# Probabilities of eight heads transposed in five 128-column blocks and weighted by a block matrix of values

**Trace summary.** One profiled execution on the slowest core, in us unless ns is written; L12 is line 12 of the kernel. 1 busy time (PEld: TensorE's weight loads), 2 busy tenths in 40 slices (PEclk: granted clock), 3 DMA queues, 4 the chain that ended last, 5 costly groups with the idle time before them and its releaser, 6 DMA issues.

```text
span 519.9 us, 8591 instructions
## 1 busy us (share of the span) xinstructions
PE 467.5 (90%) x2906; PEld 371.9 (72%) x2906; DVE 332.2 (64%) x729; ACT 184.0 (35%) x275; POOL 111.2 (21%) x177
## 2 busy tenths in 40 slices
PE   4898989989998999899899989998978986799990
PEld 3667768877986898698789868986966673465560
DVE  1976585387568757865885687487655533277774
ACT  2232354343524632643444255325413421112110
POOL 3024201040123012102401030130053005122225
PEclk9999999998999999999999999999979987699996
DMA  8801000010002000100100010000000001111100
GB/s 291 280 1 42 14 28 1 1 46 18 0 22 62 0 21 0 61 0 20 35 26 0 20 61 0 20 8 13 0 20 22 1 21 50 33 59 41 41 0 20
DMA packets 13545, 18.18 MB, mean 35 GB/s; under 512 B 2570, under 2 KB 9235, under 8 KB 13396
## 3 DMA queue, kind: packets, MB, share of 16 engines
q1 hardware_dynamic: 12562, 16.02, 9.3%
q10 hardware_dynamic: 578, 1.10, 0.7%
q0 software_dynamic: 384, 0.79, 0.6%
HBM read 13.44 MB, written 4.72 MB: 35 GB/s over the span
## 4 chain that ended last, share of the span: by engine, by line
PE 67%; issue 8%; ACT 6%; DVE 4%; POOL 2%; DMA 1%; DVEq 0%; POOLq 0%; ACTq 0%
PE psum_a L322 15%; PE psum_b L322 12%; PE psum_features L322 8%; PE psum_c L322 7%; PE psum_probs_t L483 5%; PE psum_scores L322 4%; PE psum_features L1461 4%; ACT phi L710 2%; PE psum_features L434 2%; ACT phi L713 2%; PE psum_scores L1461 2%; PE psum_a L1487 1%; PE psum_b L1487 1%; PE psum_b L450 1%; ACT x2T L691 1%
## 5 line engine op out<-in xcount | busy, mean ns | idle before, releaser
L322 PE MATMUL psum_b<-vcur,prT 77*128 77x96 f32 x512 | 66.4, 273 | 0.0
L322 PEld LDWEIGHTS psum_b<-vcur,prT 77*128 77x128 f32 x512 | 62.6, 192 | 2.7 <-ACT prT L691 2.3
L691 ACT ACTIVATE prT<-psum_probs_t 77x512 f32<-77x512 f32 x64 | 37.9, 592 | 64.2 <-PE psum_probs_t L483 63.6
L845 DVE TENSOR_REDUCE fmax<-psum_features 128x16 f32<-128x1024 f32 x32 | 39.1, 1222 | 6.9 <-PE psum_features L322 6.7
L322 PE MATMUL psum_features<-projbd,qk 64*128 64x256 f32 x256 | 36.3, 402 | 6.6 <-DVE phi L858 4.7
L483 PE MATMUL psum_probs_t<-cst,pr 128*77 128x128 f32 x256 | 39.8, 278 | 0.6 <-ACT pr L717 0.6
L858 DVE TENSOR_TENSOR phi<-psum_features,shift 128x1024 f32<-128x1024 f32 x32 | 39.2, 1224 | 1.1
L322 PEld LDWEIGHTS psum_a<-va,phi 128*128 128x128 f32 x256 | 31.6, 191 | 11.1 <-issue 10.5
L710 ACT ACTIVATE phi<-phi 128x1024 f32<-128x1024 f32 x32 | 33.5, 1048 | 11.9 <-DVE phi L858 11.9
L322 PE MATMUL psum_a<-va,phi 128*128 128x96 f32 x256 | 34.8, 279 | 3.1 <-ACT phi L713 3.1
L322 PE MATMUL psum_features<-xT,weights 128*128 128x256 f32 x128 | 32.7, 402 | 5.1 <-DMA weights<-in_w_aq 5.1
(11 more groups left out here) (209 smaller groups left out, 857.4 us busy)
## 6 DMA issues: line engine op xcount, KB each, us to landing
w<-in_w_units SPq DMA_DIRECT2D x9, 256.0 KB, 2.6
xT<-in_xT SPq DMA_DIRECT2D x8, 256.0 KB, 2.7
xrow<-in_x SPq DMA_DIRECT2D x8, 256.0 KB, 3.0
x_rows<-x SPq DMA_DIRECT2D x8, 256.0 KB, 2.1
out<-x SPq DMA_DIRECT2D x8, 256.0 KB, 2.1
w_units<-in_w_units SPq DMA_DIRECT2D x1, 1152.0 KB
cst<-in_cst ACTq DMA_DIRECT2D x1, 845.0 KB, 6.7
ctxT<-in_ctxT SPq DMA_DIRECT2D x1, 616.0 KB, 9.5
```

What stands on the lines that cost most here:

```text
L322: return nc.tensor.matmul(o, l, r, start=start, stop=stop)
L691: return nc.scalar.activation(o, i, ACT.Copy, scale=s)
L845: nc.vector.tensor_reduce(fmax[:, u, :], PX[:].rearrange("p (h m) -> p h m", m=M), AX_X, ALU.max).then_inc(f_max, 1)
```

**Old kernel.**

- median of 3 runs: 521.38 us (521.25 to 524.15)
- the profiled execution's own time: 521.82 us
- its span in the profile: 519.9 us
- mean granted TensorE clock: 0.961 of full speed

**Task.**

```python
q = proj(query, Wq, bq, Lq)          # [8, 16, 256, 16], then rotary
k = proj(key, Wk, bk, Lk)            # [8, 16, 77, 16], then rotary
v = proj(value, Wv, bv, Lk)
scores = einsum('bhqd,bhkd->bhqk', q, k) * scale
attn = softmax(scores, axis=-1)
out = einsum('bhqk,bhkd->bhqd', attn, v)
out = out.transpose(0, 2, 1, 3).reshape(B, Lq, DIM)
return out @ Wo.T + bo
```

**Patch.** A unit's probabilities are kept in 640 columns (616 and 24 zeros) and transposed in five blocks of 128 columns, regardless of where heads begin. The 20 blocks of a batch go through the PSUM bank in five groups of four; prT holds all 20. Each block is multiplied by a matrix vbd that has the values of the heads in it at their rows and columns and zeros elsewhere, 136 columns wide for the first block and 68 for the others, and the five products are accumulated in PSUM. The zeros and the column of ones of vbd are loaded once; the values of each batch are put in place by 12 DMAs issued by SyncE, from vx, which now lies in the memory of the prepared expert weights. TensorE's and ScalarE's lists of a step are rearranged accordingly, and on VectorE the last score unit goes ahead of the first division.

```diff
+KC = 5
+HALF = DC * 4 * LK
+GROUPS = 2 * TT * KC // 4
+BLOCK_HEAD = (0, 1, 3, 4, 4)
+BLOCK_WIDE = (8 * DV,) + (4 * DV,) * (KC - 1)
+BLOCK_AT = tuple(sum(BLOCK_WIDE[:i]) for i in range(KC))
+VALUES = sum(BLOCK_WIDE)
...
+def value_pieces():
+    pieces = []
+    for h in range(8):
+        at = h * LK
+        while at < (h + 1) * LK:
+            i = at // P
+            n = min((h + 1) * LK, (i + 1) * P) - at
+            pieces.append((h, at % P, BLOCK_AT[i] + (h - BLOCK_HEAD[i]) * DV, at - h * LK, n))
+            at += n
+    return pieces
+
+PIECES = value_pieces()
...
-        vx = sb("vx", [LK, B, H, DV])
-        vcur = sb("vcur", [LK, PADDED])
+        vbd = sb("vbd", [P, DC, VALUES])
-        pr = sb("pr", [P, 4, 8 * LK])
-        prT = sb("prT", [LK, 2, 4, P])
+        pr = sb("pr", [P, 4, KC * P])
+        prT = sb("prT", [P, 4 * KC, P])
...
+        vx = flat(D_.w3c, "n d")[0:LK, 0:B * D].rearrange("k (b c h e) -> k b c h e", b=B, c=DC, h=8)
...
# SyncE
+            def place_values(b):
+                after(sp, av_mm, 4, b - 1, 4)
+                for h, row, at, key, n in PIECES:
+                    values = vx[key:key + n, b, :, h, :] if isinstance(b, int) else \
+                        vx[key:key + n, bass.ds(b, 1), :, h, :].rearrange("k b c e -> k (b c) e")
+                    sp.dma_start(vbd[row:row + n, :, at:at + DK], values).then_inc(vbd_in, 16)
...
             def step(a, b, c):
+                if b is not None:
+                    if isinstance(b, int) and b == 0:
+                        sp.wait_ge(L["vbd"], 16)
+                        sp.wait_ge(pre_act, 1)
+                    if isinstance(b, int) and b == 1:
+                        sp.wait_ge(pre_act, VALUE_EVENTS)
+                    place_values(b)
                 if a is not None and not (isinstance(a, int) and a == B - 1):
                     load_x(a + 1)
...
# TensorE
-            def probs_T(b, u, s):
...
-                for j in range(4):
-                    k = 4 * s + j
-                    last = nc.tensor.transpose(PT[0:LK, j * P:(j + 1) * P], pr[:, u, k * LK:(k + 1) * LK], ident)
+            def probs_T(b, g):
+                if g < 4:
+                    after(pe, s_exp, 4, b, g + 1)
...
+                for j in range(4):
+                    n = 4 * g + j
+                    last = nc.tensor.transpose(PT[:, j * P:(j + 1) * P], pr[:, n // KC, n % KC * P:(n % KC + 1) * P], ident)
                 last.then_inc(pt_mm, 1)
-            def weigh_values(b, u, s):
...
-                for j in range(4):
-                    h = 8 * (u % 2) + 4 * s + j
-                    last = mm(PB[:, h * DV:h * DV + WIDE], prT[:, s, j, :], vcur[:, h * DV:h * DV + WIDE])
+            def weigh_values(b, u):
+                c = u % 2
+                after(pe, pt_out, GROUPS, b, u + 2)
+                if u == 0:
+                    after(pe, vbd_in, 16 * len(PIECES), b, 16 * len(PIECES))
...
+                for i in range(KC):
+                    o = (8 * c + BLOCK_HEAD[i]) * DV
+                    last = mm(PB[:, o:o + BLOCK_WIDE[i]], prT[:, KC * u + i, :],
+                              vbd[:, c, BLOCK_AT[i]:BLOCK_AT[i] + BLOCK_WIDE[i]], i == 0, i == KC - 1)
                 last.then_inc(av_mm, 1)
...
# TensorE's step: where the five groups and four units now stand
                 if A:
                     kv(a, 1)
                 if Bb:
-                    probs_T(b, 0, 0)
+                    probs_T(b, 0)
                     scores(b, 1)
...
                 if A:
                     kv(a, 3)
                 if Bb:
-                    probs_T(b, 1, 1)
-                    weigh_values(b, 1, 0)
+                    probs_T(b, 1)
+                    scores(b, 2)
+                    weigh_values(b, 0)
                 if A:
                     features_T(a, 0)
                 if Bb:
-                    weigh_values(b, 1, 1)
-                    probs_T(b, 2, 0)
-                if Bb:
+                    probs_T(b, 2)
                     scores(b, 3)
-                    probs_T(b, 2, 1)
-                    weigh_values(b, 2, 0)
+                    weigh_values(b, 1)
...
                 if Bb:
-                    weigh_values(b, 2, 1)
-                    probs_T(b, 3, 0)
+                    probs_T(b, 3)
...
                 if A:
                     features_T(a, 1)
                 if Bb:
-                    probs_T(b, 3, 1)
-                    weigh_values(b, 3, 0)
+                    probs_T(b, 4)
+                    weigh_values(b, 2)
# (weigh_values(b, 3) follows early in the next step)
...
# ScalarE
-            def pt(b, n):
...
+            def pt(b, g):
+                after(act, pt_mm, GROUPS, b, g + 1)
+                after(act, av_mm, 4, b - 1, (4 * g + 3) // KC + 1)
+                cp(prT[:, 4 * g:4 * g + 4].rearrange("p n q -> p (n q)"), PT[:]).then_inc(pt_out, 1)
...
                 elif Bb:
+                    act.wait_ge(vbd_in, 16 * len(PIECES) * B)
                     D_.prep_scalar(act, 0)
                     D_.prep_scalar(act, 1)
...
+            act.dma_start(vbd[:], g["vbd"]).then_inc(L["vbd"], 16)
             act.dma_start(cst[:, C_COSK:C_END], g["cst"][:, C_COSK:C_END]).then_inc(L["tables"], 16)
...
# VectorE
                 if Bb:
-                    norm_b(b, 0)
                     s_maximum(b, 3)
                     s_subtract(b, 3)
+                    norm_b(b, 0)
...
+            nc.vector.memset(pr[:, :, HALF:], 0.0).then_inc(pads, 1)
...
# GpSimd
-                    after(pool, av_mm, 8, b - 1, 8)
-                    gp.tensor_copy(vcur[:, 0:H * DV],
-                                   vx[:].rearrange("k b h e -> k b (h e)")[:, bass.ds(b, 1), :].rearrange("k b f -> k (b f)")).then_inc(vcur_s, 1)
```

More of the change, by code:

```diff
@@ L206, in decoder_layer @@
         x3 = sb("x3", [P, TT, D])
-        L = {n: sem("load_" + n) for n in ("cst", "tables", "qkw", "proj", "va", "oa", "ctx", "kx", "vx", "xq", "xo", "cols", "ffn")}
+        L = {n: sem("load_" + n) for n in ("cst", "tables", "qkw", "proj", "va", "oa", "ctx", "kx", "vx", "vbd", "xq", "xo", "cols", "ffn")}
         xT_loaded, xrow_loaded = sem("xT_loaded"), sem("xrow_loaded")
@@ L224, in decoder_layer @@
         x1T_mm, x1T_out, x1b_s, xq_mm, rope_m, rope_s = (sem(n) for n in ("x1T_mm", "x1T_out", "x1b_s", "xq_mm", "rope_m", "rope_s"))
-        qT_mm, qT_out, ktbd_s, vcur_s = (sem(n) for n in ("qT_mm", "qT_out", "ktbd_s", "vcur_s"))
+        qT_mm, qT_out, ktbd_s, vbd_in, pads = (sem(n) for n in ("qT_mm", "qT_out", "ktbd_s", "vbd_in", "pads"))
         s_mm, s_max, s_sub, s_exp, pt_mm, pt_out, av_mm = (sem(n) for n in ("s_mm", "s_max", "s_sub", "s_exp", "pt_mm", "pt_out", "av_mm"))
@@ L252, in decoder_layer @@
                      x2_stored, out_stored, zeroed, y1_sum, y3_sum, ft_out)
+        vx = flat(D_.w3c, "n d")[0:LK, 0:B * D].rearrange("k (b c h e) -> k b c h e", b=B, c=DC, h=8)
+        VALUE_EVENTS = 1 + B // 2
         block = ctx.enter_context(nc.Block())
@@ L309, in _ @@
             sp.wait_ge(out_stored, 16 * B)
-        VALUE_EVENTS = 1 + B // 2
         def values_bank(b):
@@ L471, in scores @@
                 last.then_inc(s_mm, 1)
-            def probs_T(b, u, s):
[L474 to L478, removed]
+            def probs_T(b, g):
+                if g < 4:
+                    after(pe, s_exp, 4, b, g + 1)
+                if g == 0:
+                    after(pe, pt_out, GROUPS, b - 1, GROUPS)
                 else:
-                    after(pe, pt_out, 8, b, n)
+                    after(pe, pt_out, GROUPS, b, g)
                 for j in range(4):
-                    k = 4 * s + j
-                    last = nc.tensor.transpose(PT[0:LK, j * P:(j + 1) * P], pr[:, u, k * LK:(k + 1) * LK], ident)
+                    n = 4 * g + j
+                    last = nc.tensor.transpose(PT[:, j * P:(j + 1) * P], pr[:, n // KC, n % KC * P:(n % KC + 1) * P], ident)
                 last.then_inc(pt_mm, 1)
-            def weigh_values(b, u, s):
[L487 to L490, removed]
+            def weigh_values(b, u):
[3 more added lines that the diff above has]
+                    after(pe, vbd_in, 16 * len(PIECES), b, 16 * len(PIECES))
                     after(pe, qT_out, 1, b, 1)
-                if n == 4:
+                if u == 2:
                     after(pe, o_b, 2, b, 1)
-                for j in range(4):
-                    h = 8 * (u % 2) + 4 * s + j
-                    last = mm(PB[:, h * DV:h * DV + WIDE], prT[:, s, j, :], vcur[:, h * DV:h * DV + WIDE])
+                for i in range(KC):
+                    o = (8 * c + BLOCK_HEAD[i]) * DV
+                    last = mm(PB[:, o:o + BLOCK_WIDE[i]], prT[:, KC * u + i, :],
+                              vbd[:, c, BLOCK_AT[i]:BLOCK_AT[i] + BLOCK_WIDE[i]], i == 0, i == KC - 1)
                 last.then_inc(av_mm, 1)
@@ L521, in step @@
                 if Cc and not A:
-                    weigh_values(c, 3, 1)
```

(55 more changed lines are left out.)

**Outcome.** Slower: a run takes 2.6% more time than it did.

The changed kernel took 534.64 us (median of four runs, 532.0 to 539.13) against 522.76 us of the kernel before beside it: a ratio of 1.026, with an interval of 1.021 to 1.032. It is slower, by about 12 us. Its profiled execution took 534.67 us, with a span of 532.9 us and a mean granted TensorE clock of 0.920, where the kernel before had 0.961.

A forecast was written before the change was run, and what follows sets the result against it. TensorE was taken to bound the steps touched, busy 45.82 of 47.20 us in a steady step. The sum 521.4 - 15 - 2 + 7 + 1 gave about 512, set to 510 us because stalls may be smaller; range 499 to 520.

The forecast's parts named there:

- The work saved on TensorE: Steady steps: 12 of 32 transposes and 24 of 64 value matmul instructions go, 3.85 us a step, 27 us over seven.
- The last placement's wait: Ninth step: ScalarE waits for the last placement before copying expert weights; their matmuls slip from 399.23 to about 407, some 7 us.
- What the steady steps keep: Steady steps: 1.6 us a step goes to waiting before the third transpose group; about 2.2 us kept, 15 us in all.
- The strongest way to the other side: Value placements: many 64-byte pieces land late, each weighing waits another 3 us, 531 us; slower in any way had chance 0.07.
- The ninth step's 2 us: Ninth step: some 2 us more gained, beyond the 15 us of the steady steps.
- Start-up: Start of the kernel: the start-up loads add 1 us.

**Why the prediction was wrong.**

The forecast was 510 us, faster than before; measured were 534.64 us against 522.76, a ratio of 1.026. **The main cause is the wait in the ninth step**: ScalarE may overwrite the memory of the values with expert weights only when the last batch's values have been placed, and the placements stood in SyncE's list behind a store that waits for x2. With the placements issued one store earlier, and nothing else changed, the kernel took 519.14 us, a ratio of 0.997, and the stretch of the ninth step fell from 50.18 to 34.06 us. That is 16.1 us, more than the whole loss of 12. A second cause weighs nearly as much: the place of one copy in ScalarE's list, which kept the steady steps from winning. With that copy moved alone the kernel took 520.93 us, a ratio of 1.001, so either repair alone brings it level with the kernel before, and it takes both to make it faster (504.93 us).

- **The work saved on TensorE** (3.85 us a steady step, from 12 transposes and 24 matmul instructions less): right. At full clock a step's busy time fell from 45.80 to 42.01 us. The ten matmul instructions of a unit (128 queries by 8 heads), one pair 136 columns wide and four pairs of 68, take 1.07 us where nothing holds them up; they were put at 1.1 (0.109 us each and a little more for the wide pair).
- **The last placement's wait** (the forecast had ScalarE wait in the ninth step for the last of the twelve placements, and TensorE's expert weight matmuls slip by some 7 us): the mechanism right, the term mis-sized. The stretch grew by 15.3 us over the kernel before, and by 16.1 over the run without the wait. First, an issue was put at 0.40 us, taken from the store of x2; an issue of a placement has a median of 0.838 us, and the twelve take 10.41 us with the gaps, and the last lands 2.02 us after its issue begins, 11.6 us after the first issue. TensorE stood for 11.99 us. The trace of the kernel before had dearer issues than that store's, among the loads of the first microseconds (0.66 us for a load of indices, 0.85 for that of ctxT). Secondly, the forecast ended with the wait, but TensorE's clock was lower too: the same 136 instructions took 4.5 us longer than with the placements issued earlier, some 1.8 of them right behind the wait, at a granted clock of 0.50.
- **What the steady steps keep** (the forecast left 2.2 of the 3.85 us a step, after 1.6 us of new waiting, put at the third group of transposes): wrong for this kernel, and at the wrong place. Over five steps the length fell only from 47.52 to 47.25 us, 0.27 us a step; at full clock it fell by 1.2 us, from 47.18 to 46.01. The step that failed counted the latency of VectorE's and ScalarE's work but not the order of ScalarE's list: the copy that the first weighing needs stood behind an exponential that was waiting for VectorE, and TensorE waited for 1.97 us. In four of the five steps the granted clock fell to its lower level behind that wait (0.93 to 0.96 over these steps; in the one at 0.93 it fell behind older waits as well), and the steps at 0.96 had 1.3 to 1.7 us more busy time than the one at full clock. With that one copy moved ahead of the exponential, and nothing else changed, the five steps took 45.56 us each and the kernel 520.93 us, though the clock still fell in two of the steps, behind waits that the kernel before had too; the wait at the third group that the forecast had meant then shows, at 0.9 us. With both repairs, the earlier placements and the copy moved ahead, steps took 45.05 us on average, 2.46 less than before the change, and 44.88 against 47.18, 2.3 less, at full clock. That is about what the forecast gave them, in a kernel that is not the one it was made for.
- **The strongest way to the other side** (the 64-byte pieces land late, and every weighing waits 3 us for them, 531 us): it did not come; that its time is close to the measured one is chance. No steady step shows TensorE waiting for a placement; the list of its waits there names only ScalarE and VectorE. The time ended on the other side by a term that the sum already had, at more than twice its size, and by a gain in the steady steps that did not come.
- **The ninth step's 2 us** (less TensorE work there): smaller. With the last wait gone the stretch is 34.06 us, with both repairs 33.59, against 34.90 before: 0.8 to 1.3 us.
- **Start-up** (1 us more): not seen. The first batch's x2 is stored at 111.60 us against 112.16; but the same store comes at 111.79 to 117.14 us in the three kernels with an order changed, so one trace cannot show 1 us.

Set against the span: up to the seventh batch's x2 the forecast was 14 us won (15 in the steady steps, less 1 at start-up), and 1.4 were; in the stretch behind it 5 lost (7 for the wait, less 2), and 15.3 were; after it nothing, and 0.8 were won. So of the 22 us between the forecast sum and the spans, 12.6 lie before the seventh batch's x2 (with the one copy moved ahead its store comes 9.5 us earlier, 387.57 against 397.11) and 10.3 in the stretch behind it. The Trainium skill, page "DMA: Bandwidth & Descriptors", section "Issuing engines are not separate DMA queues", calls the time in which a sequencer issues a DMA usually small against the DMA itself. Here the measurement differs: an issue took 0.838 us (median), where the last one's data landed 2.02 us after its issue began, and twelve issues took 10.41 us.

**What to carry to other kernels.**

Where a change lets two uses share memory, look for the last time one hands it to the other: in a pipeline's steady steps the handover may be free and at its end stand on the path with its whole issue time. When fewer instructions on the bound engine mean less cover, read the helper engines' lists in order, and put a copy that the bound engine needs next ahead of anything that waits for a third engine. Take the price of a DMA issue from a row of the same kind of transfer, or leave a factor of two in the range. Before a step's gain is read from one trace, look how far the granted clock moves a step that the edit does not touch.

**What the runs showed of the hardware that was not expected.**

- The issue of a small placement from SBUF to SBUF (up to 10 KB in pieces of 64 bytes) holds SyncE for 645 to 1044 ns, that of the 256 KB store of x2 for about 400 ns. In the ninth step the placement of 76 key rows (152 pieces) took 0.74 us and that of the one row left of the same head (2 pieces) 0.66, so in this pair the count of pieces does not make most of the price.
- A wait of TensorE of 2.0 us in a steady step was followed by work at the lower clock level in some steps (eight transposes in 1.79 us, the step at a granted clock of 0.96) and not in others (46.01 us, clock 1.00, with the same wait). With the copy moved ahead of the exponential, and this wait gone, two of the five steady steps still had 0.96, the clock falling behind waits of 0.85 and 0.52 us at the head of the step, which the kernel before has too; with the placements issued earlier as well all five had 1.00. So such a wait neither always lowers the clock nor is needed for it. In the ninth step's stretch the lower clock made 4.5 of the 16.1 us between the run with the wait of 12 us and the one without.
